# Graph kernel on one core: gathers gated by pairs of products, slot registers loaded in two parts, and fewer mask transfers

## The edit

It has four parts.

1. GpSimd, which checked the count of finished products ahead of every eighth gather of a batch, checks it ahead of every second, each time for one pair more, from batch 5 of a pass on. The counts asked for are three pairs lower at the start of a group of eight, and the same at its end.
2. The registers of `select_quad` (VectorE) and `select_pair` (TensorE) are loaded twice a unit, 16 values and then 20 (in the maximum stage 24 and 12), where they were loaded four at a time; `expand_quad` loads its two lists at once, which takes another layout of `regs_exp`.
3. In an attention layer TensorE waits for VectorE ahead of the even pair alone, for the first three additions of the quad before the last, where it waited ahead of each pair.
4. `d_neg` in memory holds the mask rows once for each head, so that 16 transfers write it in the setup where one did, and one transfer loads it for a batch where four did.

```diff
-        d_neg = dram("d_neg", [NCH, P + 1])
+        d_neg = dram("d_neg", [NB, HEADS, CB, P + 1])
-        regs_exp = sb("regs_exp", [1, RING, 2, US], I32)
+        regs_exp = sb("regs_exp", [1, RING, UQ, 2, QS], I32)
+        def quads_loaded(l, u, i):
+            new = 4 if l < 2 else 6
+            return (0, new) if i < new else (new, quads_of(u))
...                                                     # sync_program, table stores, g == 16
-                    sp.dma_start(d_neg.rearrange("(k q) f -> q k f", q=P), neg).then_inc(neg_out, 16)
+                    neg_to = d_neg.rearrange("(k n) h c f -> n h c k f", n=P // CB)
+                    for n in range(P // CB):
+                        for h in range(HEADS):
+                            sp.dma_start(neg_to[n, h], neg[n * CB:(n + 1) * CB]).then_inc(neg_out, 16)
...                                                     # mask_load
-                rows = d_neg[bass.ds(b * CB, CB), :]
-                for h in range(HEADS):
-                    sp.dma_start(nm[h * CB:(h + 1) * CB, r % 3, :], rows).then_inc(mask_in[r], 16)
+                rows = d_neg.rearrange("b h c f -> (b h c) f")[bass.ds(b * P, P), :]
+                sp.dma_start(nm[:, r % 3, :], rows).then_inc(mask_in[r], 16)
...                                                     # exp_load
-                sp.dma_start(regs_exp[:, r, :, 0:n], d_tbl[2:4, bass.ds(u * US, n)].rearrange("(a k) n -> a k n", a=1)).then_inc(exp_in[r], 16)
+                rows = d_tbl[2:4, bass.ds(u * US, n)].rearrange("k (q s) -> k q s", s=QS)
+                for k in range(2):
+                    sp.dma_start(regs_exp[:, r, 0:quads_of(u), k], rows[k:k + 1]).then_inc(exp_in[r], 16)
...                                                     # edge_gathers
-                    for m in range(4):
-                        if not isinstance(b, int) or b >= RING:
-                            pool.wait_ge(sel_done, 2 * quad(l, b - 2, 2 * m))
+                    for c in range(CB):
+                        if c % 2 == 0 and (not isinstance(b, int) or b >= RING):
+                            pool.wait_ge(sel_done, 2 * quad(l, b - 2, 0) + c // 2 - 3)
                             pool.nop(nofuse=True)
-                        elif l < 2 and pace[4 * b + m]:
-                            pool.wait_ge(ex_done, quad(l, 0, pace[4 * b + m]))
-                        elif b >= 2 and UQ * (b - 2) + 2 * m > lag:
-                            pool.wait_ge(sel_done, 2 * quad(l, b - 2, 2 * m - lag))
-                        for c in range(8 * m, 8 * m + 8):
-                            pool.indirect_dma_start(...)
+                        if c % 8 == 0 and isinstance(b, int) and b < RING:
+                            m = c // 8
+                            ...                         # the two waits of before
+                        pool.indirect_dma_start(...)
...                                                     # expand_quad
-                tiles = registers(regs_exp[0:1, r, 0, i * QS:(i + 1) * QS], (NT - 1) * 2 * HEADS)
-                chunks = registers(regs_exp[0:1, r, 1, i * QS:(i + 1) * QS], (RING * CB - 1) * HEADS)
+                slots = registers(regs_exp[0:1, r, i].rearrange("a k s -> a (k s)"), max((NT - 1) * 2, RING * CB - 1) * HEADS)
+                tiles, chunks = slots[0:QS], slots[QS:2 * QS]
...                                                     # select_pair, TensorE
-                    chunk_at[0] = registers(regs_sel[0:1, r, 0, i * QS:(i + 1) * QS], (RING * CB - 1) * RW)
+                    first, last = quads_loaded(l, u, i)
+                    if i == first:
+                        held[0] = registers(regs_sel[0:1, r, 0, first * QS:last * QS], (RING * CB - 1) * RW)
+                    chunk_at[0] = held[0][(i - first) * QS:(i - first + 1) * QS]
                     pe.wait_ge(s_made, quad(l, u, i) + 1)
                 if in_layer(l, u):
-                    free = acc_done(l, u, i - 2, 0 if k % 2 == 0 else ops - 2)
-                    if isinstance(u, int) and u == 0 and k < 5:
+                    free = acc_done(l, u, i - 2, ops - 2) if k % 2 == 0 else 0
+                    if isinstance(u, int) and u == 0 and k < 3:
                         free = acc_before(l)
...                                                     # select_quad, VectorE
-                tiles = registers(regs_sel[0:1, r, 1, i * QS:(i + 1) * QS], (NT - 1) * AW)
+                first, last = quads_loaded(l, u, i)
+                if i == first:
+                    held[0] = registers(regs_sel[0:1, r, 1, first * QS:last * QS], (NT - 1) * AW)
+                tiles = held[0][(i - first) * QS:(i - first + 1) * QS]
```

More of the change, by code:

```diff
@@ L430, in gat_loads @@
                 if l == 0:
-                    sp.wait_ge(neg_out, 16)
+                    sp.wait_ge(neg_out, 16 * (P // CB) * HEADS)
                     sp.wait_ge(goes_out, 32)
@@ L517, in step_load @@
                     sp.dma_start(ebuf[k], d_ew.rearrange("(s f) -> s f", f=SC * P)[bass.ds(n, 1)].to_broadcast([P, SC * P])).then_inc(step_in[k], 16)
-                    rows = d_neg[bass.ds(n * SC, SC), 0:P].unsqueeze(0).to_broadcast([P, SC, P])
+                    rows = d_neg.rearrange("b h c f -> (b h c) f")[bass.ds(b * P + st_ * SC, SC), 0:P].unsqueeze(0).to_broadcast([P, SC, P])
                     sp.dma_start(mbuf[k].rearrange("p (c f) -> p c f", c=SC), rows).then_inc(step_in[k], 16)
@@ L651, in body @@
                         pool.wait_ge(tp, 10)
-                    for m in range(4):
-                        if not isinstance(b, int) or b >= RING:
-                            pool.wait_ge(sel_done, 2 * quad(l, b - 2, 2 * m))
+                    for c in range(CB):
+                        if c % 2 == 0 and (not isinstance(b, int) or b >= RING):
+                            pool.wait_ge(sel_done, 2 * quad(l, b - 2, 0) + c // 2 - 3)
                             pool.nop(nofuse=True)
-                        elif l < 2 and pace[4 * b + m]:
-                            pool.wait_ge(ex_done, quad(l, 0, pace[4 * b + m]))
-                        elif b >= 2 and UQ * (b - 2) + 2 * m > lag:
-                            pool.wait_ge(sel_done, 2 * quad(l, b - 2, 2 * m - lag))
-                        for c in range(8 * m, 8 * m + 8):
-                            pool.indirect_dma_start(G[:, r, c, 0:width], None, from_table,
-                                                    bass.IndirectOffsetOnAxis(ap=idx[:, r, c:c + 1], axis=0)).then_inc(gathered[r], 16)
+                        if c % 8 == 0 and isinstance(b, int) and b < RING:
+                            m = c // 8
+                            if l < 2 and pace[4 * b + m]:
+                                pool.wait_ge(ex_done, quad(l, 0, pace[4 * b + m]))
+                            elif b >= 2 and UQ * (b - 2) + 2 * m > lag:
+                                pool.wait_ge(sel_done, 2 * quad(l, b - 2, 2 * m - lag))
+                        pool.indirect_dma_start(G[:, r, c, 0:width], None, from_table,
+                                                bass.IndirectOffsetOnAxis(ap=idx[:, r, c:c + 1], axis=0)).then_inc(gathered[r], 16)
                 batches(pool, body)
@@ L752, in expand_quad @@
                 if i == 0:
-                    pe.wait_ge(exp_in[r], 16 * unit_landed(l, r, it))
+                    pe.wait_ge(exp_in[r], 32 * unit_landed(l, r, it))
                     pe.nop(nofuse=True)
-                tiles = registers(regs_exp[0:1, r, 0, i * QS:(i + 1) * QS], (NT - 1) * 2 * HEADS)
-                chunks = registers(regs_exp[0:1, r, 1, i * QS:(i + 1) * QS], (RING * CB - 1) * HEADS)
+                slots = registers(regs_exp[0:1, r, i].rearrange("a k s -> a (k s)"), max((NT - 1) * 2, RING * CB - 1) * HEADS)
+                tiles, chunks = slots[0:QS], slots[QS:2 * QS]
                 pe.wait_ge(st_made, quad(l, u, i) + 1)
@@ L763, in tensor_program @@
             chunk_at = [None]
+            held = [None]
             def select_pair(l, u, r, it, k):
@@ L1335, in vector_program @@
                 vec.tensor_scalar(Sf[n % 3], bS[(2 + n) % 3][:, :], -1.0, None, ALU.mult).then_inc(tp_used, 1)
-            dve.wait_ge(neg_out, 16)
+            dve.wait_ge(neg_out, 16 * (P // CB) * HEADS)
             dve.wait_ge(goes_out, 32)
@@ L1415, in local_max @@
                 def local_max(b, r, it):
-                    dve.wait_ge(mask_in[r], 80 * landed(l, r, it))
+                    dve.wait_ge(mask_in[r], 32 * landed(l, r, it))
                     marked(b)
```

## What the kernel has to compute

```python
# 12500 nodes, 212500 edges sorted by dst (each node has a loop), 128 features, 4 heads of 32
def gat_conv(x):                        # twice, with relu behind each
    h = (x @ W).reshape(N, 4, 32)
    e = (h*att_src).sum(-1)[src] + (h*att_dst).sum(-1)[dst]
    e = where(e > 0, e, 0.2 * e)
    ex = exp(e - segment_max(e, dst)[dst])
    alpha = ex / segment_sum(ex, dst)[dst]
    return segment_sum(h[src] * alpha[:, :, None], dst) + bias
z = layernorm(x + relu(gat(relu(gat(x)))))
msgs = z[dst] @ Wd + z[src] @ Ws + edge_weight[:, None] * ww + bm
agg = segment_max(msgs, dst)
out = layernorm(z + relu(z @ W1a + agg @ W1b + b1) @ W2 + b2)
```

## Where the time went without the edit

| | before |
|---|---|
| time, median of 3 (lowest, highest) | 7264.72 us (7263.59, 7267.18) |
| profiled execution: its own time | 7261.29 us |
| its span | 7259.5 us |
| busy: TensorE, VectorE, ScalarE, GpSimd | 65%, 66%, 64%, 67% |
| granted TensorE clock, mean | 0.662 |
| chain that ended last: VectorE, TensorE, GpSimd, issue | 27%, 24%, 20%, 16% |

### Profiler output for the unedited kernel

The page is one execution under the profiler, slowest core; times in us unless marked ns, Lnnn a source line. Parts: engine busy times, 40 slices in busy tenths (PEclk is TensorE's granted clock), DMA queues, the critical chain, the costliest instruction groups (busy, mean ns, idle before and its releaser), DMA issues.

```text
span 7259.5 us, 135760 instructions
## 1 busy us (share of the span) xinstructions
PE 4752.3 (65%) x24383; PEld 4450.4 (61%) x24383; DVE 4783.6 (66%) x15204; ACT 4640.6 (64%) x10637; POOL 4891.2 (67%) x5170
## 2 busy tenths in 40 slices
PE   7776777777776677677777677754455555555456
PEld 6776777766776576677767677753444444444445
DVE  4666666666666746666666666676666666666667
ACT  5766666666676576666666667765555555555558
POOL 5676666766675476676666676734777777777772
PEclk6555555555555755555555555566888888888889
DMA  8444444444443354444444444426666666666664
GB/s 228 106 107 108 111 110 108 109 108 109 109 111 88 93 143 104 109 111 110 108 107 106 108 110 111 110 71 190 161 171 167 176 165 177 164 174 166 171 168 135
DMA packets 820580, 943.33 MB, mean 130 GB/s; under 512 B 185720, under 2 KB 549570, under 8 KB 819522
## 3 DMA queue, kind: packets, MB, share of 16 engines
q1 hardware_dynamic: 658962, 595.34, 29.4%
q0 software_dynamic: 160256, 335.36, 20.1%
q10 hardware_dynamic: 432, 2.45, 0.1%
HBM read 883.19 MB, written 49.44 MB: 128 GB/s over the span
## 4 chain that ended last, share of the span: by engine, by line
DVE 27%; PE 24%; POOL 20%; issue 16%; ACT 7%; DVEq 3%; DMA 2%; SPq 0%; ACTq 0%; POOLq 0%
POOL G L661 20%; PE bA L759 10%; DVE ch L1400 8%; DVE acc L1380 8%; PE bS L794 7%; ACT st L1021 3%; PE bE L794 2%; PE bM L794 2%; DVE acc L1375 2%; ACT S L1035 2%; ACT st L1025 1%; DVEq L1380 1%; DVEq L1246 1%; DVE kx L1439 1%; DVE ch L1433 1%
## 5 line engine op out<-in xcount | busy, mean ns | idle before, releaser
L661 POOL DMA_INDIRECT G<-table,idx x3328 | 3147.5, 946 | 1395.3 <-issue 952.9
L759 PEld LDWEIGHTS bA<-adst,st 128*128 128x128 f32 x7872 | 1691.6, 318 | 1045.1 <-issue 1043.4
L759 PE MATMUL bA<-adst,st 128*128 x7872 | 1662.9, 337 | 973.6 <-ACT st L1025 945.7
L794 PE MATMUL bS<-G,S 128*128 x8816 | 1843.0, 366 | 301.5 <-DVE acc L1380 284.1
L661 POOL DMA_INDIRECT G<-ztable,idx x1664 | 1570.6, 944 | 523.6 <-issue 501.1
L1035 ACT ACTIVATE S<-iota_row,nd 128x128 f32<-128x128 f32 x5904 | 1864.5, 387 | 73.3 <-issue 63.9
L794 PEld LDWEIGHTS bS<-G,S 128*128 128x128 f32 x8816 | 1611.3, 261 | 388.9 <-issue 380.8
L1380 DVE TENSOR_TENSOR acc<-acc,bS 128x136 f32 (+1 forms) x4408 | 1279.2, 290 | 523.7 <-DVE acc L1380 82.6
L1039 ACT ACTIVATE S<-S,one_col 128x512 f32<-128x512 f32 x1476 | 1065.0, 722 | 47.9
L1045 ACT ACTIVATE bP<-ch 128x128 f32<-128x128 f32 x104 | 29.3, 281 | 1326.2 <-DVE ch L1444 1326.2
L1025 ACT ACTIVATE st<-st,one_col 128x512 f32<-128x512 f32 x984 | 710.1, 722 | 31.9
(11 more groups left out here) (216 smaller groups left out, 4045.2 us busy)
## 6 DMA issues: line engine op xcount, KB each, us to landing
xr<-d_drel SPq DMA_DIRECT2D x984, 256.0 KB
xr<-in_ew SPq DMA_DIRECT2D x312, 256.0 KB
st<-d_neg SPq DMA_DIRECT2D x312, 256.0 KB
G<-table,idx POOLq DMA_INDIRECT x3328
G<-ztable,idx POOLq DMA_INDIRECT x1664
isend<-in_ew SPq DMA_DIRECT2D x104, 256.0 KB
isend<-d_neg SPq DMA_DIRECT2D x104, 256.0 KB
table<-G SPq DMA_DIRECT2D x48, 264.0 KB, 4.4
```

The costliest lines, as they stand in the source:

```text
L661: pool.indirect_dma_start(G[:, r, c, 0:width], None, from_table, bass.IndirectOffsetOnAxis(ap=idx[:, r, c:c + 1], axis=0)).then_inc(gather ...
L759: mm = pe.matmul(bA[:, bass.ds(chunks[s], HEADS)], st[:, i % 3, s, :], adf[:, bass.ds(tiles[s], HEADS)], start=False, stop=True, skip_grou ...
L794: mm = pe.matmul(bank_of(l, u, r, k)[:, j * w:(j + 1) * w], S[:, onehots(r, i), s, :], Gf[:, bass.ds(chunk_at[0][s], w)], start=True, stop ...
```

## Forecast, written ahead of the run

The prediction took the attention layers as bound by a VectorE, ScalarE, TensorE loop and the maximum stage by GpSimd's gathers. It summed 7264.7 - 26 (VectorE's loads) + 3 (mask stores) = 7242 us, range 7205 to 7270 us.

## Timing with the edit

The kernel now needs 0.73% more time.

| | before | after |
|---|---|---|
| time, median (lowest, highest) | 7264.77 us (7263.59, 7267.45) | 7319.33 us (7314.45, 7322.16) |
| ratio, 95% interval | | 1.0073 (1.0063 to 1.0084) |
| profiled execution: its own time, its span | 7261.29 us, 7259.5 us | 7315.59 us, 7313.8 us |
| first exponents of ScalarE start at | 163.56 us | 182.28 us |
| first to last exponents of the first attention layer | 2203.0 us | 2215.8 us |

The kernel is 54.6 us slower. The exponents of a batch (one ScalarE instruction a batch, 104 in all) mark where the time goes: 18.7 us are lost before the first batch, 12.8 us in the first attention layer, 19.3 us in the second, 2.3 us between the two (239.3 us to 241.6 us), and 1.2 us in all that follows, the maximum stage among it.

What follows compares the result with a forecast made beforehand.

Steps and rivals of the forecast that it cites:

- The stages and the loop: Attention layers: a VectorE, ScalarE exponents, TensorE loop, 42.6 us a batch; maximum stage: GpSimd gathers every 1.25 us, 2080 us.
- GpSimd's finer waits: Attention layers: gathers move a little earlier where nothing waits for them; maximum stage: no cost that shows; about 0 us.
- TensorE's stricter wait: Attention layers: holds pair 12 and the expansion from 1530.9 to about 1534.5, within over 8 us of slack.
- TensorE's register loads: Attention layers, behind the exponents: TensorE taken to run back to back; no term given for its register loads.
- VectorE's loads: Old quads 4 to 8: 0.4 us a batch saved, 0.15 us exposed at quad 4; net 0.25 us x 104 = 26 us gained.
- The mask stores: Setup: 16 mask stores in place of one cost about 3 us.
- sentence on the slower side: Load of twenty takes 0.8 us, 0.6 us exposed before quad 4; mask stores delay first gathers by 12 us: 7298 us.

## Looking back

### Why the prediction was wrong

The main cause of the slower time is TensorE's register load ahead of the first product of each batch. It brings 16 values in 1107 ns where it brought four in 334 ns, and it stands between the exponents and the products, where nothing hides it: TensorE comes 0.51 us later to its first product in the median batch of the 104 in the two attention layers. With TensorE's select loads alone put back to four values the kernel took 7272.6 us instead of 7319.3 us: 47 us. The second cause is the setup: the 16 mask stores hold SyncE's queue for 20.9 us ahead of the last stores of the table that GpSimd gathers from, and with one store and four mask loads, as before, the kernel took 7299.4 us: 20 us. The change was forecast at 7242 us, 23 us faster, with a range of 7205 to 7270 us; it was 55 us slower.

A quad is four slots, nine quads make a batch, and quads 4 to 8 of the batch before are added between VectorE's softmax steps.

- **The stages and the loop.** The prediction said that the attention layers are bound by a loop of VectorE, then ScalarE's exponents, then TensorE with VectorE behind it, and that the maximum stage is bound by GpSimd's gathers. That held: the losses and gains found in the layers were steps of this loop, and the gathers of the maximum stage, first to last, took 2076.2 us where they took 2076.5 us.
- **GpSimd's finer waits: 0 us.** Right. Added alone to the kernel before they gave 7268.6 us against 7267.0 us, within the interval.
- **TensorE's stricter wait: hidden.** Right. Undone alone it left the time at 7321.1 us, though TensorE's waits for VectorE fell from 697 to 539 us.
- **TensorE's register loads.** This is the step that failed: the prediction costs VectorE's register load alone, as what acts on the loop, and the sum has no term for TensorE's. It took TensorE to run back to back behind the exponents and did not ask what its sequencer has to do ahead of the first product there. The missing term was +47 us.
- **VectorE's loads: 26 us gained.** The place was right and the sizes wrong, in both directions. The load of four values was taken from the chain of waits as 0.16 us; the chain shows only the part of a load that lies on it, and its whole duration was 0.34 us. The load of twenty takes 1.35 us, and 0.59 us of it is exposed ahead of quad 4, where 0.15 us was forecast. Quads 5 and 6 gave 0.38 us each, where 0.2 us was forecast. The net is 0.17 us in place of 0.25 us a batch. That this net lies so near the forecast is luck: two errors that nearly cancel. What it is worth depends on the company: 7.5 us when it was taken back from the kernel after (7326.8 us), since the second layer kept almost none of it, and 18 us over the two layers with TensorE's loads and the mask rows put back, against the kernel before.
- **The mask stores: 3 us.** No row stood behind this term, and it was mis-sized: +20 us. The 16 stores cost their queue 1.3 us each in the mean, and the table stores behind them, on which every gather waits, have no slack. The prediction had this only in its sentence on the slower side, at 12 us. The single mask load of each batch, which the prediction did not cost, is part of the same 20 us, and nothing is left for it beyond the later start of 18 to 19 us.

The measured terms, 46.8 + 19.9 - 7.5 + 1.6 = 60.8 us, are 6 us more than the 54.6 us. The gain of VectorE's loads, 7.5 or 18 us, is uncertain by more than that. The joined loads of the expansion were not run alone, but moved no step of a batch in the kernel with TensorE's select loads and the mask rows both put back. That kernel took 7249.7 us, 0.22% less than before: some of the change does gain. Why TensorE's granted clock went from 0.662 to 0.644 stays open. It was 0.647 also with TensorE's loads alone put back and 0.648 in the kernel that took 7249.7 us, so it isn't what made the time.

### What to carry to other kernels

Joining register loads saves only the small fixed part of each and moves the rest to one place; ask for every engine, not only the one you set out to help, what the large load stands in front of, and let the load ahead of the first product stay small. The duration of a sequencer's instruction is read from its own record, not from the piece of it that the chain of waits shows. Where transfers are added in a setup, look at what stands behind them in the same queue: here 20.4 us more of a queue's time made the first gather start 18.7 us later, since the table stores behind were what the first stage waits for.

### What the runs showed of the hardware

A register load took about 75 ns and 64.6 ns more for each value on TensorE's sequencer (334, 591, 1107 and 1367 ns for 4, 8, 16 and 20 values), and on VectorE's 344 and 1352 ns for 4 and 20, which is 63 ns a value. The Trainium skill, "Runtime: NRT & Kernel Launch", section "Instruction fetch mechanics", says that a TENSOR_LOAD costs about 200 ns a register "even for bulk"; it speaks of loads from HBM. The runs agree that the cost goes by the register, but from tables on the chip it is a third of that, and the measurement decides here.

An issue of the mask store from SyncE's queue took 0.51 us in the kernel before, for one store of 128 partitions. The 16 stores in a row, of 32 partitions each, took 0.59 to 2.06 us each, 1.3 us in the mean. The record of one issue is not its whole price: the table store right behind the single mask store took 3.75 us of the queue, where the last ones of the setup took 0.36 us. In the maximum stage a check that has passed costs GpSimd nothing between two gathers: they start 1.25 us apart with and without one.
